# One ring of seven PSUM banks, a joined last block of w1, and new instruction lists, in a kernel of attention and gated feed-forward layers

**Profile.** How to read it: one execution, slowest core, us unless ns; L and a number is a source line. 1 busy time by engine, 2 the same in 40 slices (tenths; PEclk the granted TensorE clock), 3 DMA queues, 4 the chain that set the end, 5 groups by cost and what they waited for, 6 DMA issues and landing times.

```text
span 824.7 us, 19698 instructions
## 1 busy us (share of the span) xinstructions
PE 768.1 (93%) x7120; PEld 669.2 (81%) x7120; DVE 626.0 (76%) x1735; ACT 572.6 (69%) x1401; POOL 538.3 (65%) x698
## 2 busy tenths in 40 slices
PE   4999999983798999999999999997999999999987
PEld 4777887762566889898998978896989889898877
DVE  5888888871687887878788787879787878868732
ACT  4467777763376777786877868795968777686934
POOL 4235555654575776767667786868786776868634
PEclk9899999998799999999999999999999999999999
DMA  4043352211000001000000302020201010010111
GB/s 142 13 100 103 91 154 102 61 48 39 0 1 27 1 26 41 14 28 14 27 14 27 116 1 66 14 96 15 72 1 52 2 52 27 27 54 1 40 39 39
DMA packets 44881, 36.81 MB, mean 45 GB/s; under 512 B 10301, under 2 KB 42737, under 8 KB 44785
## 3 DMA queue, kind: packets, MB, share of 16 engines
q1 hardware_dynamic: 42880, 31.80, 13.1%
q10 hardware_dynamic: 1904, 3.76, 1.3%
HBM read 22.96 MB, written 8.39 MB: 38 GB/s over the span
## 4 chain that ended last, share of the span: by engine, by line
PE 60%; DVE 5%; ACT 3%; POOL 3%; issue 2%; DMA 1%; SPq 1%; POOLq 0%; DVEq 0%; ACTq 0%
PE l_ps L1165 15%; PE l_ps L1089 14%; PE l_ps L1176 7%; PE l_ps L1148 6%; PE l_ps L1136 5%; PE l_ps L1114 5%; PE l_ps L1123 4%; PE l_ps L1101 4%; PE l_ps L1070 1%; ACT l_probs L1226 1%; DVE l_probs L1361 1%; POOL r_w1lo L192 1%; DMA r_yn<-y 1%; DVE l_ssq L1323 1%; DVE l_rot L1331 1%
## 5 line engine op out<-in xcount | busy, mean ns | idle before, releaser
L1286 POOL TENSOR_TENSOR l_probs<-l_probs,l_share 128x128 f32<-128x128 f32 (+1 forms) x256 | 124.5, 517 | 82.5 <-DVE l_share L1366 82.5
L1226 ACT ACTIVATE l_probs<-l_probs,l_nm 128x128 f32<-128x128 f32 (+1 forms) x256 | 113.5, 445 | 23.2 <-DVE l_nm L1361 22.9
L1271 POOL TENSOR_TENSOR l_rnorm<-l_ssq,l_mhalf 128x8 f32<-128x8 f32 x64 | 104.4, 1638 | 37.3 <-DVE l_ssq L1341 37.0
L1361 DVE CUSTOM_DVE_ANT_0 l_probs<-l_ps,r_mask,l_rnorm 128x128 f32<-128x128 f32 (+1 forms) x256 | 92.8, 409 | 6.1 <-PE l_ps L1114 4.0
L1301 POOL TENSOR_TENSOR l_ulo<-l_uf,l_uhi 128x256 fp32r<-128x256 f32 x96 | 71.3, 744 | 26.0 <-ACT l_uhi L1252 25.8
L803 DVE TENSOR_REDUCE x_nm<-x_ps 128x2 f32<-128x512 f32 x128 | 79.9, 683 | 10.8 <-PE x_ps L538 9.3
L1165 PE MATMUL l_ps<-l_zThi,r_w1hi 128*128 128x256 f32 x384 | 84.0, 300 | 4.4 <-issue 4.3
L1232 ACT ACTIVATE l_probsT<-l_ps 128x384 f32<-128x384 f32 x128 | 58.3, 485 | 41.3 <-PE l_ps L1123 41.3
L1165 PE MATMUL l_ps<-l_zTlo,r_w1hi 128*128 128x256 f32 x384 | 77.1, 283 | 0.0
L1165 PE MATMUL l_ps<-l_zThi,r_w1lo 128*128 128x256 f32 x384 | 76.9, 281 | 0.0
L654 ACT ACTIVATE x_probs<-x_ps 128x512 f32<-128x512 f32 x128 | 66.1, 607 | 6.8 <-PE x_ps L565 5.7
(11 more groups left out here) (163 smaller groups left out, 2399.0 us busy)
## 6 DMA issues: line engine op xcount, KB each, us to landing
r_yn<-y SPq DMA_DIRECT2D x16, 256.0 KB, 2.7
x_xin<-in_x SPq DMA_DIRECT2D x8, 256.0 KB, 2.8
x_cin<-in_ctx SPq DMA_DIRECT2D x8, 256.0 KB, 3.1
x_xres<-in_x SPq DMA_DIRECT2D x8, 256.0 KB, 4.6
x<-x_x SPq DMA_DIRECT2D x8, 256.0 KB, 5.5
y<-x_y SPq DMA_DIRECT2D x8, 256.0 KB, 2.1
l_h<-l_y SPq DMA_DIRECT2D x16, 128.0 KB, 2.7
y<-l_h SPq DMA_DIRECT2D x8, 256.0 KB, 2.1
```

Of the source, the lines that this page charges most:

```text
L1226: last = act.activation(probs[:, g, at], probs[:, g, at], ACT.Exp, scale=-1.0, bias=nm[:, b, g, t:t + 1], accum_out=total[:, b, g, t:t + 1])
L1271: pool.tensor_tensor(rnorm[:, b, t, c], ssq[:, b, t, c], mhalf[:, :], ALU.pow).then_inc(norm_ready.sem, 1)
L1286: last = pool.tensor_tensor(p, p, share[:, b, g, t:t + 1].to_broadcast([P, (t + 1) * P]), ALU.mult)
L1361: last = dve.tensor_tensor_reduce(probs[:, g, at], bank("scores", j, g)[:, at], mask[:, at], rnorm[:, b, t, 1, g:g + 1], BIGGEST, ALU.add, ...
```

**Old kernel.**

| | before |
|---|---|
| median of 3 executions | 827.42 us (827.36 to 829.26) |
| profiled execution, its own time | 826.51 us |
| its span in the profile | 824.7 us |
| TensorE busy | 768.1 us (93%), 7120 matmuls |
| VectorE busy | 626.0 us (76%) |
| ScalarE busy | 572.6 us (69%) |
| GpSimd busy | 538.3 us (65%) |
| mean granted TensorE clock | 0.981 |

**Reference program.**

```
x = x + cross_attention(layernorm(x), ctx)
x = x + ffn(layernorm(x))          # ffn: both layers below; B, N, D = 8, 256, 256

def _layer(x, ...):                # 2 layers, 8 heads of 64, window 128
    h = shift_token(x)             # second half of the features moved by one token
    q, k, v = split(h @ wqkv, 3)
    q, k = rotary_xpos(l2norm(q) * qs, l2norm(k) * ksc)
    x = x + local_attention(q, k, v) @ wo
    h = shift_token(x)
    h = (h - mean(h)) / sqrt(var(h) + 1e-5) * lg + lb
    a, g = split(h @ w1 + b1, 2)   # 2 * 682 columns
    x = x + (a * gelu(g)) @ w2 + b2
    return x
```

**Change tried.**

- The values' products join the shared ring, which now has seven banks; w2's sums keep a bank apart.
- The last 42 channels of both halves of w1 are put side by side in one block of 128 columns (the gate's at column 64), so that one sum of six matmuls gives both, and the gate's rows lie on partitions 64 to 105.
- The normalised rows, turned and scaled (stage scale_z), are written back into their PSUM bank and no longer to a buffer z in SBUF; high_z and low_z read them there, and the bank is held until low_z.
- The first rotary term of k is written back into the bank of k's projection, after the two swapped terms have been taken from it; add_k reads it there, and the bank is held until add_k.
- A copy that only carries an order on VectorE becomes a reciprocal.
- The lists of all engines are new. TensorE's is shown; those of the other engines change in the same manner.

```diff
--- before.py
+++ after.py
@@ -47,6 +47,9 @@
 HID = int(D * 4 * 2 / 3)
 J = -(-HID // P)
 HID_LAST = HID - (J - 1) * P
+WHOLE = (J - 1) * P
+HALF = P // 2
+LAST = slice(HALF, HALF + HID_LAST)
 VW = 32
 MASKED = 1e30
 BIGGEST = 3e38
@@ -143,10 +146,10 @@
 
     wqkv = weights("wqkv", [P, KD, 3 * INNER])
     wo = weights("wo", [P, HP, D])
-    w1 = weights("w1", [P, KD, 2 * HID + P - HID_LAST])
+    w1 = weights("w1", [P, KD, 2 * WHOLE + P])
     w2 = weights("w2", [P, J, D])
     y_in = [Count(sem(f"y_in{b}"), [(j,) for j in range(JOBS) if j % 2 == b], 16) for b in range(2)]
-    weights_in = {piece: Count(sem("in_" + piece), [(l,) for l in range(LAYERS)], 32 if piece == "w2" else 16) for piece in PIECES}
+    weights_in = {piece: Count(sem("in_" + piece), [(l,) for l in range(LAYERS)], {"w1": 64, "w2": 32}.get(piece, 16)) for piece in PIECES}
     high, low = [{piece: Count(sem(name + piece), [(l,) for l in range(LAYERS)]) for piece in PIECES} for name in ("high_", "low_")]
     return Kept(ident, yn, table, b1, b2, ln, mask, wqkv, wo, w1, w2, sem("ident_in"), y_in, sem("table_ready"), sem("small_in"),
                 weights_in, high, low)
@@ -160,7 +163,7 @@
     if piece == "wo":
         return [[w[:, :, :]] for w in kept.wo]
     if piece == "w1":
-        return [[w[:, :, 0:2 * HID]] for w in kept.w1]
+        return [[w[:, :, 0:2 * WHOLE + HID_LAST], w[:, :, 2 * WHOLE + HALF:2 * WHOLE + HALF + HID_LAST]] for w in kept.w1]
     return [[w[:, 0:J - 1], w[0:HID_LAST, J - 1]] for w in kept.w2]
 
 
@@ -169,8 +172,17 @@
     if piece in "kqv":
         c = COLUMNS["kqv".index(piece)]
         sources = [io["wqkv"][l].rearrange("(k p) n -> p k n", p=P)[:, :, c * INNER:(c + 1) * INNER]]
-    elif piece in ("wo", "w1"):
+    elif piece == "wo":
         sources = [io[piece][l].rearrange("(k p) n -> p k n", p=P)]
+    elif piece == "w1":
+
+        source, landing = io["w1"][l].rearrange("(k p) n -> p k n", p=P), kept.w1[2]
+        for c in range(2):
+            engine.dma_start(landing[:, :, c * WHOLE:(c + 1) * WHOLE],
+                             source[:, :, c * HID:c * HID + WHOLE]).then_inc(kept.weights_in["w1"].sem, 16)
+            engine.dma_start(landing[:, :, 2 * WHOLE + c * HALF:2 * WHOLE + c * HALF + HID_LAST],
+                             source[:, :, c * HID + WHOLE:(c + 1) * HID]).then_inc(kept.weights_in["w1"].sem, 16)
+        return
     else:
         sources = [io["w2"][l, 0:(J - 1) * P].rearrange("(k p) n -> p k n", p=P), io["w2"][l, (J - 1) * P:HID]]
     for to, source in zip(parts_of(kept, piece)[2], sources):
@@ -211,7 +223,7 @@
             m = (J - 1) * P
             sp.dma_start(kept.b1[:, l, c, 0:J - 1], src[0:m].rearrange("(j p) -> p j", p=P),
                          allow_slow_non_contiguous=True).then_inc(done, 16)
-            sp.dma_start(kept.b1[0:HID_LAST, l, c, J - 1:J], src[m:HID].rearrange("(p j) -> p j", j=1),
+            sp.dma_start(kept.b1[LAST, l, c, J - 1:J], src[m:HID].rearrange("(p j) -> p j", j=1),
                          allow_slow_non_contiguous=True).then_inc(done, 16)
         sp.dma_start(kept.b2[:, l], io["b2"][l].partition_broadcast(P)).then_inc(done, 16)
         for c, name in enumerate(("ln_g", "ln_b")):
@@ -674,7 +686,7 @@
             pool.memset(va[:, :, :, :, XD:XD + 1], 1.0).then_inc(set_up, 1)
             for i in range(2):
                 pool.memset(kept.w2[i][:, J - 1].bitcast(F32), 0.0).then_inc(padded, 1)
-                pool.memset(kept.w1[i][:, :, 2 * HID:].bitcast(F32), 0.0).then_inc(padded, 1)
+                pool.memset(kept.w1[i][:, :, 2 * WHOLE + HID_LAST:].bitcast(F32), 0.0).then_inc(padded, 1)
 
             def root(s, i):
                 b = s % 2
@@ -832,41 +844,41 @@
 
 
 
-    PE_ORDER = [("project", 3, 0), ("project", 3, 1), ("project", 3, 2), ("turn_probs", 2, 4), ("turn_h", 1, 0),
-                ("values", 2, 0), ("values", 2, 1), ("project", 3, 3), ("down", 0, 4), ("turn_probs", 2, 5), ("down", 0, 5),
-                ("project", 3, 4), ("project", 3, 5), ("turn_probs", 2, 6), ("hidden", 1, 0), ("turn_probs", 2, 7),
-                ("values", 2, 2), ("values", 2, 3), ("hidden", 1, 1), ("hidden", 1, 2), ("turn_qk", 3, 0), ("turn_qk", 3, 1),
-                ("turn_qk", 3, 2), ("turn_qk", 3, 3), ("hidden", 1, 3), ("scores", 3, 0), ("output", 2, 0), ("output", 2, 1),
-                ("scores", 3, 1), ("scores", 3, 2), ("scores", 3, 3), ("hidden", 1, 4), ("turn_probs", 3, 0),
-                ("hidden", 1, 5), ("turn_y", 4, 0), ("turn_probs", 3, 1), ("down", 1, 0), ("down", 1, 1), ("down", 1, 2),
-                ("turn_probs", 3, 2), ("down", 1, 3), ("turn_probs", 3, 3)]
...
+    PE_ORDER = [("turn_probs", 0, 4), ("project", 1, 4), ("hidden", -2, 0), ("hidden", -2, 1), ("project", 1, 5),
+                ("values", 0, 0), ("values", 0, 1), ("hidden", -2, 2), ("turn_probs", 0, 5), ("turn_probs", 0, 6),
+                ("turn_probs", 0, 7), ("hidden", -2, 3), ("values", 0, 2), ("values", 0, 3), ("turn_qk", 1, 0),
+                ("hidden", -2, 4), ("turn_qk", 1, 1), ("hidden", -2, 5), ("turn_qk", 1, 2), ("turn_qk", 1, 3),
+                ("output", 0, 0), ("output", 0, 1), ("scores", 1, 0), ("scores", 1, 1), ("scores", 1, 2), ("scores", 1, 3),
+                ("turn_h", -1, 0), ("down", -2, 0), ("down", -2, 1), ("turn_y", 2, 0), ("down", -2, 2), ("down", -2, 3),
+                ("down", -2, 4), ("turn_probs", 1, 0), ("turn_probs", 1, 1), ("down", -2, 5), ("project", 2, 0),
+                ("project", 2, 1), ("turn_probs", 1, 2), ("project", 2, 2), ("turn_probs", 1, 3), ("project", 2, 3)]
...
 
     def jobs(order):
 
@@ -877,8 +889,8 @@
         return [(j, g) for name, j, g in jobs(order) if name in stages]
 
     TURNS = ((1, 0), (0, 0), (1, 1), (0, 1))
-    RINGS = dict.fromkeys(("turn_y", "project", "turn_qk", "scores", "turn_probs", "output", "turn_h", "hidden"), (0, 1, 2, 3, 4, 5))
-    RINGS |= {"values": (6,), "down": (7,)}
+    RINGS = dict.fromkeys(("turn_y", "project", "turn_qk", "scores", "turn_probs", "values", "output", "turn_h", "hidden"), (0, 1, 2, 3, 4, 5, 6))
+    RINGS |= {"down": (7,)}
     units, occupant, turn = {}, {}, {}
 
     def take_bank(ring, *unit):
@@ -932,7 +944,6 @@
         yT = [sb("yT" + s, [P, 2, 2 * (N + GAP)], F32R) for s in ("hi", "lo")]
         zT = [sb("zT" + s, [P, 2, KD, N], F32R) for s in ("hi", "lo")]
         sq = sb("sq", [P, 2, INNER], F32)
-        z = sb("z", [P, KD, N], F32)
         gate = sb("gate", [P, 2, N], F32)
         ssq = sb("ssq", [P, 2, T, 2, H], F32)
         rnorm = sb("rnorm", [P, 2, T, 2, H], F32)
@@ -958,7 +969,7 @@
         yT_hi, yT_lo = count("yT_hi", did(ACT_ORDER, "high_y")), count("yT_lo", did(DVE_ORDER, "low_y"))
         sq_ready, ssq_sum = count("sq_ready", did(ACT_ORDER, "square")), count("ssq_sum", did(DVE_ORDER, "sum_squares"))
         floored, terms_ready = count("floored", did(DVE_ORDER, "floor")), count("terms_ready", did(DVE_ORDER, "rotate"))
-        norm_ready = count("norm_ready", did(POOL_ORDER, "power"))
+        swapped, norm_ready = count("swapped", did(DVE_ORDER, "rotate")), count("norm_ready", did(POOL_ORDER, "power"))
         k_sum, q_sum = count("k_sum", did(DVE_ORDER, "add_k")), count("q_sum", did(POOL_ORDER, "add_q"))
         k_ready, v_ready = count("k_ready", did(POOL_ORDER, "scale_k")), count("v_ready", did(ACT_ORDER, "copy_v"))
         turned_hi, turned_lo = count("turned_hi", did(ACT_ORDER, "high_qk")), count("turned_lo", did(DVE_ORDER, "low_qk"))
@@ -983,10 +994,10 @@
 
         reader = {
             "turn_y": lambda j, g: yT_lo.of(j, 0),
-            "project": lambda j, g: (v_ready.of(j, g // 3) if g % 3 == 2 else terms_ready.of(j, 2 * (g // 3) + g % 3)),
+            "project": lambda j, g: (k_sum.of(j, g // 3), terms_ready.of(j, 2 * (g // 3) + 1), v_ready.of(j, g // 3))[g % 3],
             "turn_qk": lambda j, g: turned_lo.of(j, g), "scores": lambda j, head: max_ready.of(j, head),
             "turn_probs": lambda j, head: probsT_ready.of(j, head), "values": lambda j, g: o_lo.of(j, g),
-            "output": lambda j, g: y1_ready.of(j, 0), "turn_h": lambda j, g: z_ready.of(j, 0),
+            "output": lambda j, g: y1_ready.of(j, 0), "turn_h": lambda j, g: z_lo.of(j, 0),
             "hidden": lambda j, g: uf_ready.of(j, g), "down": lambda j, g: y2_ready.of(j, 0),
         }
 
@@ -1013,6 +1024,10 @@
         def halves(tile, b):
 
             return tile[:, b].rearrange("p (d c) -> p d c", d=2)[:, :, 0:N]
+
+        def scaled(j):
+
+            return bank("turn_h", j, 0)[:, :].rearrange("p (d t) -> p d t", d=KD)
 
         products = ((0, 0), (0, 1), (1, 0))
 
@@ -1158,10 +1173,10 @@
                             pe.wait_ge(*kept.low["w1"].of(l))
                         pe.wait_ge(*z_lo.of(j, 0))
                     wait_emptied(pe, "hidden", j, g)
-                    for a in range(2):
+                    for a in range(2 if g < J - 1 else 1):
```

(62 more changed lines are left out.)

**Predicted.** TensorE was taken to bound the layers, busy 188.10 of 190 us. Six fewer matmuls a job gave 827.4 - 11.3 = 816.1 us, the other terms about cancelling or staying in slack; range 809 to 826 us.

**Effect.** Change in run time: -2.8%.

The changed kernel took 803.84 us (median of four, 802.77 to 805.51) beside 827.39 us of the kernel before; the ratio is 0.972 with a 95% interval of 0.9687 to 0.9752, so about 23 us less. The forecast was 816.1 us with 809 to 826 as the range: the direction held, the size was half of the measured one.

What follows compares the result with a forecast made beforehand.

Steps and rivals of the forecast that it cites:

- The join: Sixth block of w1: both halves share one sum, six fewer matmuls, 0.71 us a job, 11.3 us over 16 jobs.
- The order of the list: TensorE's list: eleven steps from four-byte work instead of nine cost 2.9 us; scores in one run return about as much.
- The ring: Shared PSUM ring: strongest contrary case, TensorE waits 1 us a round for held banks, about 832 us; slower had chance 0.11.
- The write-backs: PSUM operands on VectorE and ScalarE: claimed to stay in those engines' slack; no size given.
- Start and end: Last job: covering the 3.7 us wait for normalised rows should about equal one more starting round without hidden work.

**Why the prediction had the direction right and the size wrong.**

The forecast was 816.1 us, that is 11.3 us less; the kernel became 23.6 us faster by the medians (827.39 to 803.84). The main cause is the time that TensorE itself needs: in the profiled executions the two layers take 25.0 us less, 18.6 us of that as busy time of TensorE (590.4 to 571.8 us) and 6.4 us as waits (28.85 to 22.45 us). Of the 18.6 us about half is the joined block, with its 96 fewer matmuls. The other half takes no matmul away: with the new lists, ring and write-backs alone the same 4736 matmuls keep TensorE busy for 580.8 us instead of 590.4. For the larger part that is the new order of its list, in which the scores stand in one run.

- **The join, sized at 0.71 us a job and 11.3 us in all: right on TensorE, too large in the time.** With the join alone a filled round went from 36.09 to 35.39 us. TensorE's busy time in the layers fell by 9.6 us, but the time only by about 6 us (822.63 us beside 828.54), because its waits grew by 4.3 us where it depends on other engines, at the start, the change of layer and the end. The sum took every round as filled. (The filled round itself was put at 34.7 us from 280 matmuls; the records hold 4736 / 16 = 296 of them and 36.09 us, which does not touch the sum.) What the join is worth on top of the rest of the change is less sure: 9.0 us between the layers of the two profiled executions, about 3.6 us between the two ratios, whose intervals allow from nearly nothing to 7.
- **The order of the list, priced as 2.9 us more for eleven instead of nine steps from four-byte work (transposes, value products) to the others and 2.9 us less for the scores in one run, so nothing: this step failed.** Without the join the new lists, ring and write-backs make the filled round 35.48 us instead of 36.09, 0.61 us or 9.8 us over 16 rounds. The 0.09 us for a step out of transposes were misread: the first pair of products takes that much longer, but the three transposes ahead of it take 0.24 us instead of 0.32, so two more such steps cost nothing. And the scores in one run were priced too low: scores, hidden and output together fell by 0.4 us a round without the join and by 0.3 with it, 5 to 6.5 us over 16 rounds. That an order has this price was shown by putting the scores between the two halves of the output, with no instruction and no bank changed: the round grew by 0.62 us and the time by some 9 us. Of the 0.62 us, 0.4 stand at the two more borders between the two kinds, and 0.2 are a wait for a bank. The last 0.2 us of the 0.61 are the turned rows (0.97 to 0.77 us) and the turned q and k (1.67 to 1.56), less 0.14 that the projection takes more; no run took them apart.
- **The ring, of which the forecast feared a wait of 1 us a round for banks: it did not come, because the values share a ring of seven banks.** In the changed kernel the 190 us from 300 to 490 us are filled without a gap. With the values' products back on a bank of their own and six banks in the ring, the same lists took 845.70 us, with waits for banks in nearly every round (15.7 us in 15 waits for the values' bank alone). What the ring would give under the old lists was not run; here it is what lets the new order run.
- **The write-backs (normalised rows and a rotary term put back into PSUM), said to stay in the slack of VectorE and ScalarE: wrong by about 5.5 us.** With them undone the changed kernel took 809.32 us, and the intervals of the two ratios allow 2 to 9 us. VectorE was indeed busy only 80% of the filled rounds, but TensorE's in-order list waits for single results, and the rotation of q, which frees a bank for hidden, came later. Ahead of it the k sum and a small comparison, both on SBUF, had stretched (in one round 0.79 and 0.57 us against 0.68 and 0.16), so the rotation started 0.5 us later after the k sum's start. That is 0.25 us in a filled round; what the write-backs give at the start and at the change of layer was not taken apart.
- **Start and end, called even: nearly so.** The wait for the normalised rows near the end, which was to vanish, is 3.1 us instead of 3.7; why was not followed. Most of the waits that went are those at the change of layer. The four rounds there took 11.5 us more than four filled ones before (39.99 + 36.17 + 42.12 + 37.60 - 4 x 36.09) and 6.0 us after (35.53 + 34.97 + 34.92 + 40.27 - 4 x 34.91); the forecast had no term for them. Without the join this gain is there already, so it belongs to the rest of the change; which of the lists brings it was not taken apart.

**What to carry to other kernels.**

When one engine is filled to 99%, its busy time is still not its least time: measure a round from start to start, and add up each stage's step in it, borders between kinds of matmul included, before taking an order as neutral. Work removed from such an engine pays in full only in filled rounds; count the filled ones and expect the rest to turn into waits. An order in a ring of buffers must be judged together with the ring: here the old split of the banks cost the new lists some 41 us, and one entry moved by two places some 40 us.

**What the runs showed of the hardware.**

A switch between the 128-row output matmuls and the 64-row scores cost about 0.2 us, half of it in the last matmuls before it and half in the first behind it (0.57 and 0.59 us instead of 0.47 for four output matmuls), although TensorE's listed busy time was unbroken. The Trainium skill, "TensorEngine Tiling (Array Packing)", Key Properties, says that changing the tiling mode drains TensorE; the trace shows no drain as such, but a price at each of these borders, which agrees. That listed durations (0.28 us) are longer than the steps (0.118 us) also hides short waits: the 0.16 us ahead of hidden, with the write-backs undone, appears in the steps, while the idle time of four filled rounds is 0.02 us. The 0.2 us for the last scores' bank does not appear in it at all.

A VectorE operation with both operands in SBUF can stand still behind one of GpSimd. In the kernel with the write-backs undone, while GpSimd made the low part of the second layer's w1:

```profile
571.71 6.65 POOL L204 TENSOR_TENSOR r_w1lo<-r_w_landing,r_w1hi 128x2644 fp32r<-128x2644 f32 x2 [0.60 <-ACT r_w1hi L196]
572.19 5.96 DVE L1419 TENSOR_TENSOR l_zTlo<-l_z,l_zThi 128x512 fp32r<-128x512 f32 x1 [1.66 <-ACT l_zThi L1256]
```

In the changed kernel low_z reads PSUM and takes 0.69 us beside the same GpSimd operation. A comparison of 128x8 elements in SBUF, 0.16 us in the median, is held up, and it stands ahead of the rotation and the sum of k (L1363), for which TensorE waits 3.6 us there:

```profile
567.89 6.23 POOL L204 TENSOR_TENSOR r_w1lo<-r_w_landing,r_w1hi 128x2644 fp32r<-128x2644 f32 x2 [0.60 <-ACT r_w1hi L196]
568.32 0.69 DVE L1420 TENSOR_TENSOR l_zTlo<-l_ps,l_zThi 128x512 fp32r<-128x512 f32 x1 [1.62 <-ACT l_zThi L1255]
...
570.88 2.93 DVE L1359 TENSOR_TENSOR l_ssq<-l_ssq,l_floor 128x8 f32<-128x8 f32 x1
```

The Trainium skill, "SBUF — State Buffer", Who interferes with whom, says that a VectorE instruction with two SBUF inputs contends with a GpSimd instruction that reads SBUF, and that one with at most one SBUF input, outside its two-port modes, does not. The traces agree: 5.96 us against 0.69 for the same elements once one input stands in PSUM.
